# Stores of rows, keys and values moved to the SyncE queue, first weights held for three row chunks, last row reload ahead of the bands, output weights held back

### Which function is being tuned?

```python
def layer(x, q_w, k_w, v_w, o_w, o_b, us, W_r, W_k, W_v, mu_r, mu_k):      # x: (8, 4096, 1024)
    xn = layernorm(x)                                # no scale, no shift
    q, k, v = heads(xn @ q_w), heads(xn @ k_w), heads(xn @ v_w)            # 16 heads of 64
    s = (q * sigmoid(us)) @ k.T / sqrt(64)
    s = where((j % 4 == 0) | (abs(i - j) <= 8), s, -inf)                   # i query, j key
    attn = (softmax(s) @ v) @ o_w + o_b
    prev = concatenate([zeros, xn[:, :-1]])
    xr = mu_r * xn + (1 - mu_r) * prev
    xk = mu_k * xn + (1 - mu_k) * prev
    ffn = sigmoid(xr @ W_r.T) * (square(relu(xk @ W_k.T)) @ W_v.T)
    return x + attn + ffn
```

### What was edited?

Four things move. The stores of xnT, ktcst and vst go from GpSimd's queue to SyncE's, in between its loads, each behind the wait that GpSimd had. At the start four row chunks are loaded instead of three (the fourth into x2[0]), GpSimd issues weights only after the third has landed, and the key weights come in two halves of columns, each with its own semaphore. At the end of stage one the reload of row block 30 (`load_again(4 * NT - 2)`) stands before the waits on the value stores and before the first bands; block 31 still stands behind them. The output weights wo are issued only after the last row store and the first scores, and TensorE waits for them at the first output product. Besides, VectorE waits for the bias only between the gate product and the sum, and the queries start when all but the last of the gate products are taken.

```diff
--- before.py
+++ after.py
@@ -117,7 +117,8 @@
 
 
     c_ld, us_ld, ob_ld = sem("c_ld"), sem("us_ld"), sem("ob_ld")
-    w_ld = [sem(f"w_ld{i}") for i in range(5)]
+    wk_ld = [sem(f"wk_ld{i}") for i in range(2)]
+    w_ld = [sem(f"w_ld{i}") for i in range(4)]
     ones_set, us_exp, us_step, mu_done = sem("ones_set"), sem("us_exp"), sem("us_step"), sem("mu_done")
     x_ld = [sem(f"x_ld{i}") for i in range(3)]
     bn_part, bn_done, lnv_done, rstd_done = sem("bn_part"), sem("bn_done"), sem("lnv_done"), sem("rstd_done")
@@ -194,37 +195,57 @@
             return first + pr, None
         return (None, None) if pr == 0 else (first, first + 1) if pr == 1 else (first + pr, None)
 
+    def x_buffer(n):
+
+        return x2[0] if n == 3 else xin[n if n < 3 else (n - 4) % 3]
+
+    def x_loaded(n):
+        return (x2_ld[0], 16) if n == 3 else (x_ld[n if n < 3 else (n - 4) % 3], 16)
+
+    def x_count(n):
+
+        return 16 if n <= 3 else 16 * ((n - 4) // 3 + 2)
+
     def sync_program(sp):
         sp.dma_start(out=ident[:], in_=ident_h).then_inc(c_ld, 16)
-        for n in range(3):
-            sp.dma_start(out=xin[n], in_=x[n * 128:(n + 1) * 128, :]).then_inc(x_ld[n], 16)
+        for n in range(4):
+            sp.dma_start(out=x_buffer(n), in_=x[n * 128:(n + 1) * 128, :]).then_inc(*x_loaded(n))
         sp.dma_start(out=mu_sb[:], in_=mu).then_inc(c_ld, 16)
         sp.dma_start(out=tiny[:, 0:1], in_=us).then_inc(us_ld, 16)
         sp.dma_start(out=obrep[:], in_=o_b).then_inc(ob_ld, 16)
         def load_x(n):
-            if n >= 3:
+            if 4 <= n < 7:
+                sp.wait_ge(xn_done, n - 3)
+            elif n >= 7:
                 sp.wait_ge(xn_done, n - 2)
-            sp.dma_start(out=xin[n % 3], in_=x[n * 128:(n + 1) * 128, :]).then_inc(x_ld[n % 3], 16)
+            sp.dma_start(out=x_buffer(n), in_=x[n * 128:(n + 1) * 128, :]).then_inc(*x_loaded(n))
 
         def load_again(r):
+            if r == 0:
+                sp.wait_ge(xn_done, 4)
             if r >= 2:
                 sp.wait_ge(y_st[r % 2], 16 * (r // 2))
             sp.dma_start(out=x2[r % 2], in_=x[r * 128:(r + 1) * 128, :]).then_inc(x2_ld[r % 2], 16)
 
-        load_x(3)
-        for t in range(NT - 1):
-            for n in range(4 * t + 4, 4 * t + 8):
-                load_x(n)
-            for r in range(4 * t, 4 * t + 4):
-                load_again(r)
-        load_again(4 * NT - 4)
-        load_again(4 * NT - 3)
-
-        sp.wait_ge(k_st, 16 * NT)
-        sp.dma_start(out=masks[:], in_=masks_h).then_inc(mask_ld, 16)
-        for i in range(3):
-            sp.wait_ge(v_st[i], 16 * NT)
-        sp.wait_ge(edge_set, 2)
+        for t in range(NT):
+            if t + 1 < NT:
+                for n in range(4 * t + 4, 4 * t + 7):
+                    load_x(n)
+            sp.wait_ge(xT_evac, 4 * (t + 1))
+            sp.dma_start(out=xnT_scr[t], in_=xnT[:]).then_inc(xT_st, 16)
+            if t + 1 < NT:
+                load_x(4 * t + 7)
+            load_again(4 * t)
+            load_again(4 * t + 1)
+            sp.wait_ge(k_evac, 8 * (t + 1))
+            sp.dma_start(out=ktc_scr[:, :, t * 384:(t + 1) * 384],
+                         in_=ktcst[:].rearrange("p (i w) -> p i w", i=8)).then_inc(k_st, 16)
+            for f in range(1, 4):
+                sp.wait_ge(v_evac, 4 * t + f + 1)
+                sp.dma_start(out=v_rows[t, f - 1], in_=vst[f - 1]).then_inc(v_st[f - 1], 16)
+            if t + 1 < NT:
+                load_again(4 * t + 2)
+                load_again(4 * t + 3)
 
         def load_band(t):
             lo = 384 * t - 6
@@ -237,12 +258,18 @@
                 sp.dma_start(out=bandv[t % 2][v0 - vlo: v1 - vlo, c * 1536:(c + 1) * 1536],
                              in_=v_scr[v0:v1, :]).then_inc(bv_ld[t % 2], 16)
 
-        load_band(0)
+        sp.wait_ge(xn_done, 4 * NT)
         sp.wait_ge(xr_done, 8 * NT)
         sp.wait_ge(v_ps, 4 * NT)
         sp.wait_ge(xT_st, 16 * NT)
         sp.dma_start(out=xnq[:], in_=xnT_scr[0]).then_inc(xq_ld, 16)
+        sp.wait_ge(k_st, 16 * NT)
+        sp.dma_start(out=masks[:], in_=masks_h).then_inc(mask_ld, 16)
         load_again(4 * NT - 2)
+        for i in range(3):
+            sp.wait_ge(v_st[i], 16 * NT)
+        sp.wait_ge(edge_set, 2)
+        load_band(0)
         load_again(4 * NT - 1)
         sp.wait_ge(fill_ps, 8)
         sp.dma_start(out=xnq[:], in_=xnT_scr[1]).then_inc(xq_ld, 16)
@@ -270,7 +297,12 @@
             sp.dma_start(out=yio[f], in_=y_scr[r * 128:(r + 1) * 128, :]).then_inc(y2_ld[f], 16)
 
     def gpsimd_program(gp):
-        for i, (dst, src) in enumerate(((wk, k_w), (wv, v_w), (wfk, wk_t), (wfr, wr_t), (wfv, wv_t))):
+        gp.wait_ge(x_ld[2], 16)
+        for half in range(2):
+            w = slice(512 * half, 512 * half + 512)
+            gp.dma_start(out=wk.rearrange("p (i m) -> p i m", i=8)[:, :, w],
+                         in_=k_w.rearrange("(i p) m -> p i m", p=128)[:, :, w]).then_inc(wk_ld[half], 16)
+        for i, (dst, src) in enumerate(((wv, v_w), (wfk, wk_t), (wfr, wr_t), (wfv, wv_t))):
             gp.dma_start(out=dst.rearrange("p (i m) -> p i m", i=8),
                          in_=src.rearrange("(i p) m -> p i m", p=128)).then_inc(w_ld[i], 16)
         gp.memset(vs[:].rearrange("p (k w) -> p k w", w=192)[:, :, 64:128], 1.0)
@@ -279,7 +311,7 @@
         gp.wait_ge(ob_ld, 16)
 
         def add_bias(r):
-            gp.wait_ge(x2_ld[r % 2], 16 * (r // 2 + 1))
+            gp.wait_ge(x2_ld[r % 2], 16 * (r // 2 + 1) + (16 if r % 2 == 0 else 0))
             gp.tensor_tensor(x2[r % 2], x2[r % 2], obrep[:], ALU.add).then_inc(ob_added, 1)
 
         def store_y(r):
@@ -287,21 +319,10 @@
             gp.dma_start(out=y_scr[r * 128:(r + 1) * 128, :], in_=x2[r % 2]).then_inc(y_st[r % 2], 16)
 
         for t in range(NT):
-            gp.wait_ge(xT_evac, 4 * (t + 1))
-            gp.dma_start(out=xnT_scr[t], in_=xnT[:]).then_inc(xT_st, 16)
-            gp.wait_ge(k_evac, 8 * (t + 1))
-            gp.dma_start(out=ktc_scr[:, :, t * 384:(t + 1) * 384],
-                         in_=ktcst[:].rearrange("p (i w) -> p i w", i=8)).then_inc(k_st, 16)
             if t == NT - 1:
                 gp.wait_ge(k_ps, 8 * NT)
                 gp.dma_start(out=wq.rearrange("p (i m) -> p i m", i=8),
                              in_=q_w.rearrange("(i p) m -> p i m", p=128)).then_inc(wq_ld, 16)
-            for f in range(1, 4):
-                gp.wait_ge(v_evac, 4 * t + f + 1)
-                gp.dma_start(out=v_rows[t, f - 1], in_=vst[f - 1]).then_inc(v_st[f - 1], 16)
-            if t == NT - 1:
-                gp.dma_start(out=wo.rearrange("p (i m) -> p i m", i=8),
-                             in_=o_w.rearrange("(i p) m -> p i m", p=128)).then_inc(wo_ld, 16)
                 gp.wait_ge(xn_done, 4 * NT)
                 gp.memset(bandv[0][0:6, 0:1536], 0.0).then_inc(edge_set, 1)
                 for i in range(3):
@@ -317,6 +338,10 @@
             store_y(4 * t + 2)
             store_y(4 * t + 3)
 
+        gp.wait_ge(v_ps, 4 * NT)
+        gp.wait_ge(s_ps, 1)
+        gp.dma_start(out=wo.rearrange("p (i m) -> p i m", i=8),
+                     in_=o_w.rearrange("(i p) m -> p i m", p=128)).then_inc(wo_ld, 16)
         for t in range(NT):
             for f in range(4):
                 gp.wait_ge(fill_evac, o_fill(t, 2 * f + 1) + 1)
@@ -331,9 +356,9 @@
 
         def statistics(n):
             lo = 24 * (n % 4)
-            v.wait_ge(x_ld[n % 3], 16 * (n // 3 + 1))
-            v.bn_stats(lnsml[:, lo:lo + 6], xin[n % 3][:, 0:512]).then_inc(bn_part, 1)
-            v.bn_stats(lnsml[:, lo + 6:lo + 12], xin[n % 3][:, 512:1024]).then_inc(bn_part, 1)
+            v.wait_ge(x_loaded(n)[0], x_count(n))
+            v.bn_stats(lnsml[:, lo:lo + 6], x_buffer(n)[:, 0:512]).then_inc(bn_part, 1)
+            v.bn_stats(lnsml[:, lo + 6:lo + 12], x_buffer(n)[:, 512:1024]).then_inc(bn_part, 1)
             v.wait_ge(bn_part, 2 * (n + 1))
             v.bn_aggr(lnsml[:, lo + 12:lo + 14], lnsml[:, lo:lo + 12]).then_inc(bn_done, 1)
 
@@ -342,7 +367,7 @@
             v.wait_ge(rstd_done, n + 1)
             if n >= 2:
                 v.wait_ge(xT_ps, n - 1)
-            v.tensor_scalar(xn[n % 2], xin[n % 3], lnsml[:, lo + 12:lo + 13], lnsml[:, lo + 15:lo + 16],
+            v.tensor_scalar(xn[n % 2], x_buffer(n), lnsml[:, lo + 12:lo + 13], lnsml[:, lo + 15:lo + 16],
                             ALU.subtract, ALU.mult).then_inc(xn_done, 1)
 
         def take_transposed(n):
@@ -428,7 +453,6 @@
                     take_transposed(n1 + m - 1)
             for f in range(4):
                 r = 4 * t + f
-                v.wait_ge(ob_added, r + 1)
                 for half in range(2):
                     n = 8 * t + 2 * f + half
                     xh = x2[r % 2][:, half * 512:(half + 1) * 512]
@@ -438,6 +462,7 @@
                                  bank(group_bank(40 * t + 24 + 2 * (2 * f + half) + 1))
```

(21 more changed lines are left out.)

### What did one profiled run look like?

One profiled execution on the slowest core, in us unless ns is written; L12 is line 12 of the kernel. 1 busy time (PEld: TensorE's weight loads), 2 busy tenths in 40 slices (PEclk: granted clock), 3 DMA queues, 4 the chain that ended last, 5 costly groups with the idle time before them and its releaser, 6 DMA issues.

```text
span 1410.7 us, 20647 instructions; the slowest of 8 cores (1400.1 to 1410.7 us)
## 1 busy us (share of the span) xinstructions
PE 1302.8 (92%) x6912; PEld 524.2 (37%) x6912; DVE 635.8 (45%) x965; ACT 877.1 (62%) x1168; POOL 147.2 (10%) x151
## 2 busy tenths in 40 slices
PE   1939999999999999975899999999999999999995
PEld 1414444444444444432233333333333333333332
DVE  3513838383838383423244333444433344443342
ACT  0402424242424242410799999999999999999991
POOL 2101212222222121111000000000000000000000
PEclk9969999999999999997999999999999999999998
DMA  9973434343433332891304114132141221402202
GB/s 182 199 167 120 146 119 147 125 141 120 146 118 147 120 146 76 190 199 64 92 1 136 46 46 137 45 119 79 46 137 46 88 80 61 150 16 90 75 33 88
DMA packets 49035, 151.08 MB, mean 107 GB/s; under 512 B 4404, under 2 KB 12596, under 8 KB 46888
## 3 DMA queue, kind: packets, MB, share of 16 engines
q1 hardware_dynamic: 27832, 77.41, 18.6%
q0 software_dynamic: 21104, 72.36, 17.4%
HBM read 106.76 MB, written 57.67 MB: 117 GB/s over the span
## 4 chain that ended last, share of the span: by engine, by line
PE 68%; ACT 18%; DMA 5%; issue 5%; another core or an unknown queue 2%; DVE 1%; POOL 1%; ACTq 0%; SPq 0%; DVEq 0%; POOLq 0%
PE ps L593 36%; ACT W L573 13%; PE ps L704 11%; PE ps L696 7%; PE ps L654 5%; PE ps L665 5%; DMA B<-x 3%; ACT W L570 2%; ACT W L556 1%; ACT W L555 1%; DMA v_scr<-B 1%; PE ps L584 1%; DMA y_scr<-B 1%; PE ps L689 1%
## 5 line engine op out<-in xcount | busy, mean ns | idle before, releaser
L573 ACT ACTIVATE W<-ps 128x1024 bf16<-128x1024 f32 x512 | 502.0, 1026 | 14.9 <-PE ps L696 7.1
L593 PE MATMUL ps<-W,B 128*128 128x512 bf16 x1536 | 337.1, 380 | 15.5 <-DVE B L437 15.5
L704 PE MATMUL ps<-W,vs 128*128 128x512 bf16 x1024 | 309.8, 384 | 1.5 <-ACT W L573 1.5
L593 PE MATMUL ps<-B,W 128*128 128x512 bf16 x1024 | 230.6, 384 | 2.8 <-DVE B L362 1.6
L593 PEld LDWEIGHTS ps<-W,B 128*128 128x128 bf16 x1536 | 150.0, 98 | 196.6 <-issue 19.8
L459 DVE COPY W<-ps 128x512 f32<-128x512 f32 x64 | 44.3, 692 | 381.8 <-PE ps L704 381.8
L654 PE MATMUL ps<-B,W 128*128 128x512 bf16 x512 | 151.1, 388 | 10.3 <-DVE B L437 7.4
L665 PE MATMUL ps<-W 128*128 128x512 bf16 x512 | 151.2, 385 | 5.3 <-DVE W L467 5.3
L593 PEld LDWEIGHTS ps<-B,W 128*128 128x128 bf16 x1024 | 100.7, 99 | 123.7 <-issue 9.1
L549 ACT ACTIVATE B<-ps 128x512 f32<-128x512 f32 x64 | 38.2, 597 | 169.8 <-PE ps L593 142.5
L437 DVE TENSOR_TENSOR B<-B,ps 128x512 f32<-128x512 f32 x64 | 43.9, 686 | 175.4 <-POOL B L283 108.3
(11 more groups left out here) (68 smaller groups left out, 1021.0 us busy)
## 6 DMA issues: line engine op xcount, KB each, us to landing
B<-x SPq DMA_DIRECT2D x64, 512.0 KB, 6.8
y_scr<-B POOLq DMA_DIRECT2D x32, 512.0 KB, 3.2
B<-y_scr SPq DMA_DIRECT2D x32, 512.0 KB, 13.6
out<-B POOLq DMA_DIRECT2D x32, 512.0 KB, 3.0
B<-v_scr SPq DMA_DIRECT2D x30, 324.0 KB
v_scr<-B POOLq DMA_DIRECT2D x24, 384.0 KB, 3.1
xnT_scr<-B POOLq DMA_DIRECT2D x8, 1024.0 KB, 5.3
B<-xnT_scr SPq DMA_DIRECT2D x8, 1024.0 KB, 5.3
```

The costliest lines, as they stand in the source:

```text
L573: a.activation(pbuf[g % 4], src, AF.Exp).then_inc(e_done, 1)
L593: inst = pe.matmul(bank(group_bank(n)), weights(i), moving(i), start=(i == 0), stop=(i == 7))
L704: inst = pe.matmul(bank(4 + h), vs[:, g * 1536 + pr * 192 + 64 * h: g * 1536 + pr * 192 + 64 * h + 128], pbuf[g % 4][:, h * 512:(h + 1) * ...
```

### How long did it take before?

| | before |
|---|---|
| time, median of 3 (lowest to highest) | 1411.68 us (1410.37 to 1412.16) |
| the profiled execution's own time | 1412.34 us |
| its span on the slowest core (all cores) | 1410.7 us (1400.1 to 1410.7) |
| TensorE matmul busy, of the span | 1302.8 us (92%) |
| ScalarE, VectorE, GpSimd busy | 877.1, 635.8, 147.2 us |
| issue of the five weights, L274 | 1.59, 2.63, 3.51, 4.37, 5.24 us |
| first key product, tile 0 | 33.36 us |
| first gate product, tile 0 (after the stall ends at 94.03) | 106.44 us |
| DMA share, 10 to 90 us / 100 to 110 us | 1.03 to 1.08 / 0.00 |
| granted clock, 80 to 100 us / 630 to 640 us | 0.50 / 0.50 |
| TensorE's waits from 130 to 600 us | none |
| last gate pairs: TensorE stalls from 626.7, resumes at | 642.23 us |
| first query product of stage two | 653.17 us |

### What did the forecast say?

TensorE was taken to bound stage one, standing still at two places. From 1411.7 us, 11 at the start and 22 at the end of stage one were subtracted, attention unchanged: 1379 us, range 1371 to 1393.

### Did it help?

Change in run time: -0.8%.

The changed kernel takes 1400.88 us (median) against 1411.68 us, a ratio of 0.992 (95% interval 0.9897 to 0.9942): 11 us gained, where 33 were forecast and 1393 was the upper end of the range. The profiled span is 1399.6 us (core 1) against 1410.7 (core 5).

The account below looks back on a forecast made before the run.

Parts of the forecast that it names:

- 11 us at the start: Start of stage one: gate products begin at 95 us instead of 106.4, 11 us gained.
- 22 at the end of stage one: End of stage one: gate products run through to about 629 us, queries start there instead of at 653.2; about 22 us gained.
- TensorE is the bound between 130 and 600 us: Stage one: TensorE bounds it and waits for nothing between 130 and 600 us.
- The danger that the forecast named: SyncE's in-order queue holds next tile's rows behind stores: 6 us in each of seven tiles, 1421 us; chance of slower 0.03.
- the stall for the store of xnT goes: Start: TensorE's 22.9 us wait for the copy into xnT goes, as its store lands long before needed on SyncE's queue.
- the gate products start at 95 us: Start: the last weight lands at about 95 us, so gate products start then instead of at 106.4; 11 us gained.
- the term of the bytes: Start: holding weights back and letting 2.9 MB of stores overtake them moves the last weight's landing from 90 to about 95 us.
- holding the weights back costs little: Start: DMA engines are full and the same bytes must pass; with stores overtaking, the last weight lands at about 95 us.
- the gate products of the last tile run through and the queries start at once: End of stage one: waits of 15.5 and 7.4 us go, gate products run to about 629 us and queries start there.
- the value stores wait behind wq and wo: End of stage one: GpSimd waits until 605.2 us for value stores behind wq and wo, making block 28's bias late.
- only 1 to 2 us are left for block 31: End of stage one: block 31's reload still lies behind the first bands; 1 to 2 us are left for it.

### Why the forecast of 1379 us was wrong: the stores that were freed pushed the last weight back, and block 31 stayed late

The forecast counted on 11 us at the start and 22 at the end of stage one, 33 in all. The slowest cores' traces have 2.4 us lost at the start, 15.7 gained at the end, and 2.1 lost behind it. So 13.4 of the missing 22 us lie at the start, 6.3 at the end of stage one.

**That TensorE is the bound between 130 and 600 us: right.** From the second tile's start to the last tile's first gate product both kernels take 466.56 us. The danger that the forecast named, rows held back behind stores on SyncE's queue for 6 us in each tile, did not arise.

**That the stall for the store of xnT goes once that store leaves the queue of the weights: right.** The store landed in about 10 us instead of 59.3, and the 22.9 us wait disappeared.

**That the gate products start at 95 us, for 11 us gained: wrong, and this is the main cause of the small result.** They started at 106.8 us instead of 106.4. The step that failed is the term of the bytes: the forecast let 2.9 MB of stores overtake the weights and gave them, together with the held issue, 5 us (the last weight at 95 instead of 90), a size that rested on no row; it measured 16.4. The trace of the kernel before had a price: the packets of its SyncE queue, 5.81 MB, took 18.2% of the 16 engines' time over 110 us, 3.4 us per MB, which would have made some 10 us of the stores alone. In the kernel before, those stores cost the last weight nothing, since they went through the engines after it. In the changed kernel they take turns with it, and the last weight landed at 106.4 instead of 90.0 us. What shows the cause: with the weights issued at once the first gate product (median of the cores, 105.4 in the changed kernel) comes at 102.2 us; with, in addition, only 1.9 MB of the stores (keys and values of the first tile) put behind the last weight, at 93.35, and the kernel falls from 0.9917 to 0.9851 of the time before, some 9 us. The last weight tells the same on the slowest cores: it landed at 90.0 us before, at 93.8 with only the store of xnT ahead of it (and the keys in halves), at 102.1 with keys and values ahead too, and at 106.4 with the weights also held. The Trainium skill says in "DMA: Bandwidth & Descriptors", section "SWDGE vs HWDGE vs iDMA", that an engine round-robins between its internal queues, with the two kinds of descriptor generation on different ones. By that rule a store on SyncE's queue does not wait behind the weights but takes slots from them; the trace agrees: the store of keys landed in 21.3 us amid the weights and in 4.6 us without them.

**That holding the weights back costs little, as the same bytes have to pass: right in kind, and my first suspicion after the result was wrong.** The held issue looked guilty, 12.6 us later for wv_t. Yet with the wait taken out the last weight landed only about 4 us earlier and the kernel took 1397.9 us, ratio 0.9917 against 0.992 for the changed kernel; and with the wait alone added to the kernel before it took 1411.9 instead of 1409.7 us, the last weight landing 2.2 us later. The two halves of the key weights were not it either: one piece instead gave 101.6 for 102.2 us at the first gate product.

**That the gate products of the last tile run through and the queries start at once: right.** The waits of 15.5 and 7.4 us are gone, and the queries started at 633.1 instead of 653.2 us. 629 was forecast, on the times of the kernel before and without the 11 us of the start. From the last tile's first gate product to the first query it took 30.1 us where about 28 were forecast; a wait of 2.3 us for VectorE's squares came in. One reading beside this was wrong: the forecast had the value stores wait behind wq and wo, but wo was issued at 589.28 us, after the last of them (588.75), so only wq lay ahead of them. No run separates what the moved stores, wo, block 30 and the earlier start of the queries each gave of the 15.7 us.

**That only 1 to 2 us are left for block 31: wrong.** TensorE finished two groups of queries and then waited 6.3 us, since VectorE was held by the bias of that block. Its reload went out at 633.6 us because the store of block 29 needed 8.4 us to land among the band loads. With the reload also ahead of the bands that store landed in about 3 us, the wait fell to 1.1 us, the stretch from the last tile's first gate product to the first scores fell from 52.3 to 43.9 us (1.4 of it ahead of the edit and not its doing), and the kernel took 1390.2 us, 0.9862 of the time before. So the end of stage one gave 15.7 us where 22 were forecast.

**What the sum left out.** The 13 us wait ahead of the first gate product took the clock to 0.50, back to 1.00 by 112 us: some 2 us more before the second tile. A shorter wait does it too: with keys and values put behind the last weight TensorE waited 5.25 us, and the clock was 0.50 from 94 to 98 us; the first gate product came 13.1 us earlier than before there, the second tile only 11.2 (medians of the cores). By that, an estimate, gate products that start at 95 us would have given some 9 us at the second tile, not 11. At the very end 1.8 us more passed from the start of the last 64 matmuls. This is no chance of one core: the median of the eight is 26.1 us instead of 24.2, and 26.1 to 26.5 in three more runs of kernels with the change. It lies behind the issue of the last store (9.0 us to the end instead of 7.3), which lands in 3 us in both; no run tells what it is.

The 1.9 MB of keys and values moved the first gate product by 8.8 us, 4.6 us per MB. On the slowest cores 6.0 us of this are the engines' time for the stores' own packets, 3 us per MB, and 1.8 us that the same weights took longer beside them; why their packets take longer is open. The store of xnT, 1 MB, stayed ahead in all of these, as TensorE needs its landing. The two cures together, keys and values behind the last weight and block 31 ahead of the bands, were not run; each alone gave 8 to 9 us.

### What carries over to other kernels?

When a queue of loads is what the next stage waits for, moving a store out of it does not make the store free: ask what now passes ahead of the last load, and price it by the DMA engines' busy time in that stretch, and take that as the least (here 3.2 us per MB, where 4.6 were measured). Move only the store that someone waits for, and let the others stay behind the last load. When a reload waits for a store to land, keep bulk loads that nobody needs yet out of the few microseconds in between.

### What did the runs show of the hardware that I had not expected?

GpSimd's additions hold VectorE up. While GpSimd added the bias of two blocks, two of VectorE's products of 512 columns took 4.64 us; such a product otherwise takes 0.43. Timeline of the changed kernel:

```profile
600.61 0.43 DVE L450 TENSOR_TENSOR B<-B 128x512 bf16<-128x512 bf16 x1 [1.30 <-ACT B L567]
...
601.87 4.82 POOL L315 TENSOR_TENSOR B<-B,obrep 128x1024 f32<-128x1024 f32 x2
602.34 4.64 DVE L450 TENSOR_TENSOR B<-B 128x512 bf16<-128x512 bf16 x2 [1.30 <-ACT B L567]
```

TensorE lost 2.3 us to it. GpSimd itself lost little: its two additions took 4.82 us here and 4.66 in the kernel before. Over the whole of stage one the change moved the bias additions against VectorE's work, and the cost with them: the products of relu had a mean of 825 ns before and 486 after, the mixes of xr (L414 before, L439 after) one of 739 before and 1091 after. The Trainium skill says in "SBUF — State Buffer", section "Who interferes with whom", that an operation of VectorE with two inputs in SBUF contends with one of GpSimd that reads SBUF, and calls the port pair that they share an exclusive lock. The trace agrees: the two products end within 0.3 us of GpSimd's two additions.
